# A four-layer attention kernel: VectorE operands moved into PSUM, layer norms moved to ScalarE, a root moved from GpSimd to VectorE, first loads issued from two engines

## What was changed

Five things change, and the two tables with them.

- **Recurrence.** `spread_values` writes the values one token later, and a product of the identity with the initial state fills column 0 of the same bank. DVE multiplies the bank by the keys in place (the keys get a column of ones in front) and scans from the bank into the state. The copy of the initial state is gone; the bank is freed after the scans, behind a drain.
- **Negated maxima.** In self and cross attention the maxima go to the first 8 columns of the tile's own score bank, and DVE's shift reads them there. The bank is freed after the shift, not after the masked product.
- **Layer norms.** ACT applies them (`s_norm`, two activations with a scale and a bias per partition), and POOL adds the 1e-5 and works out the bias, in three more small instructions.
- **Heads' norm.** Seed, Newton steps and the row product run on DVE instead of POOL. DVE, not ACT, takes y out of its bank and adds the bonus there, so that PE's centring has two products instead of four. The decay projections run as halves of 128 tokens.
- **First loads.** ACT issues `w_a` (in two halves), `vecs`, `ident` and the small constants; SP starts with `inT`. PE waits for `vecs` and `ident` instead of for the three prologues.
- `ORDER` and `BANKS` are other strings of nearly the same length.

```diff
@@ pe_b: spread_values, centring
-                        ins = pe.matmul(t[n][:, e * T:(e + 1) * T], spread[q, e, :], L.bv[q, m, :], start=True, stop=True)
...
+                        pe.matmul(tokens(t[n][:, e * T:(e + 1) * T])[:, :, 1:S], spread[q, e, :], tokens(L.bv[q, m, :])[:, :, 0:S - 1],
+                                  start=True, stop=True)
+                for n in range(2):
+                    i = i0 + n
+                    pe.matmul(t[n][:, :].rearrange("p (e b t) -> p e b t", e=2, b=G)[:, :, :, 0], ident[:, :], L.s0[:, m, 2 * i:2 * i + 2, :],
+                              start=True, stop=True).then_inc(bk.full_sem((g, "spread", m, i)), 1)
...
             for m in range(CT):
-                pe.matmul(t[:, m * T:(m + 1) * T], centre, L.bonus[:, m, :], start=True, stop=False)
-                ins = pe.matmul(t[:, m * T:(m + 1) * T], centre, L.yc[:, m, :], start=False, stop=True)
+                ins = pe.matmul(t[:, m * T:(m + 1) * T], centre, L.yc[:, m, :], start=True, stop=True)
@@ v_attention
-            def shift(j, src):
-                v.tensor_reduce(A.nmax[:, j, :], src, AX_X, ALU.max, negate=True)
+            def shift(j, src, nmax):
+                v.tensor_reduce(nmax, src, AX_X, ALU.max, negate=True)
                 v.drain()
-                return v.tensor_tensor(grid(A.probs[j]), src, A.nmax[:, j, :].unsqueeze(2).to_broadcast([P, n, S]), ALU.add)
+                v.tensor_tensor(grid(A.probs[j]), src, nmax.unsqueeze(2).to_broadcast([P, n, S]),
+                                ALU.add).then_inc(bk.free_sem((g, tag, "scores", j)), 1)
...
-                    shift(j, grid(A.probs[j])).then_inc(sig["shifted"].sem, 1)
+                    shift(j, grid(A.probs[j]), bk.tile((g, tag, "scores", j))[:, 0:n])
@@ v_b: steps, y, the root
-                v.tensor_copy(st[:, :, :, 0], L.s0[:, m, 2 * i:2 * i + 2, :])
-                src = bk.tile(key)[:, :].rearrange("p (e b t) -> p e b t", e=2, b=G)
-                kt = tokens(L.bk[:, m, :])
-                v.tensor_tensor(st[:, :, :, 1:S], src[:, :, :, 0:S - 1],
-                                kt[:, :, 0:S - 1].unsqueeze(1).to_broadcast([P, 2, G, S - 1]), ALU.mult).then_inc(bk.free_sem(key), 1)
+                kv = bk.tile(key)[:, :].rearrange("p (e b t) -> p e b t", e=2, b=G)
+                v.tensor_tensor(kv, kv, L.bk[:, m, :, 0:S].unsqueeze(1).to_broadcast([P, 2, G, S]), ALU.mult)
                 v.drain()
                 w = L.wS[:, m, :, :].rearrange("p b t -> p (b t)")
                 for e in range(2):
-                    s = st[:, e, :, :].rearrange("p b t -> p (b t)")
-                    ins = v.tensor_tensor_scan(s, w, s, 0.0, ALU.mult, ALU.add)
+                    ins = v.tensor_tensor_scan(st[:, e, :, :].rearrange("p b t -> p (b t)"), w, bk.tile(key)[:, e * T:(e + 1) * T], 0.0,
+                                               ALU.mult, ALU.add)
                 ins.then_inc(sig["scanned"].sem, 1)
+                v.drain().then_inc(bk.free_sem(key), 1)
...
+            key = (g, "y")
+            v.wait_ge(bk.full_sem(key), bk.full_at(key))
+            v.tensor_tensor(flat(L.yc[:, :, :]), bk.tile(key)[:, :], flat(L.bonus), ALU.add).then_inc(bk.free_sem(key), 1)
+            yield
...
+            v.tensor_scalar(r.bitcast(I32), var.bitcast(I32), -0.5, RSQRT_SEED, ALU.mult, ALU.add)
+            v.drain()
+            for _ in range(3):
+                v.tensor_tensor(t, r, r, ALU.mult)
+                v.drain()
+                v.scalar_tensor_tensor(t, t, -0.5, var, ALU.mult, ALU.mult)
+                v.drain()
+                v.scalar_tensor_tensor(r, t, 1.5, r, ALU.add, ALU.mult)
+                v.drain()
@@ layer norms: v_norm gone, s_norm new, p_rstd longer
+        def s_norm(s, g, tag, xn, x):
...
+            s.wait_ge(sig["rstd"].sem, sig["rstd"].at(g, NORM[tag]))
+            for tt in range(TT):
+                ins = s.activation(xn[:, tt, :], x[:, tt, :], ACT.Identity, scale=L.rstd[:, tt:tt + 1], bias=L.shift[:, tt:tt + 1])
+            ins.then_inc(sig["normed"].sem, 1)
...
+            ins = p.tensor_tensor(L.rstd[:, :], L.mv[:, :, 1], exponent[:, 0:1].to_broadcast([P, TT]), ALU.pow)
+            if tag != "l0":
                 p.drain()
-            p.tensor_tensor(L.rstd[:, :], L.mv[:, :, 1], exponent[:, 0:1].to_broadcast([P, TT]), ALU.pow).then_inc(sig["rstd"].sem, 1)
+                p.tensor_scalar(L.mv[:, :, 0], L.mv[:, :, 0], -1.0, None, ALU.mult)
+                p.drain()
+                ins = p.tensor_tensor(L.shift[:, :], L.mv[:, :, 0], L.rstd[:, :], ALU.mult)
```

More of the change, by code:

```diff
@@ L27 @@
 NL = 4
-ARENA = 7042
+ARENA = 7044
 NORM_AT = 7024
@@ L240, in __init__ @@
                 self.stats, self.mv, self.rstd = self.at(NORM_AT, TT, 6), self.at(NORM_AT + 12, TT, 2), self.arena[:, NORM_AT + 16:NORM_AT + 18]
+                self.shift = self.arena[:, NORM_AT + 18:NORM_AT + 20]
                 self.sumsq = self.stats[:, :, 0]
@@ L629, in pe_b @@
                     for ct in range(CT):
-                        ins = pe.matmul(t[64:128, 0:T], W["decay_w1"][:, ct, :], x(ct), start=(ct == 0), stop=(ct == CT - 1))
+                        for h in range(2):
+                            ins = pe.matmul(t[S * h:S * h + S, 0:P], W["decay_w1"][:, ct, :], x(ct)[:, P * h:P * h + P],
+                                            start=(ct == 0), stop=(ct == CT - 1))
                     ins.then_inc(bk.full_sem(key), 1)
@@ L1243, in s_b @@
             sig = L.sig
+            s_norm(s, g, "ln1", L.b_xn, L.x)
+            yield
             s_normT(s, g, "ln1", lambda ct: L.xaS[:, ct, :, 1:S + 1], "ln1_w", "ln1_b")
@@ L1288, in s_c @@
             sig = L.sig
+            s_norm(s, g, "ln2", L.c_xn, L.x)
+            yield
             s_normT(s, g, "ln2", lambda ct: L.xcS[:, ct, :, 1:S + 1], "ln2_w", "ln2_b")
@@ L1299, in s_c @@
             s.activation(flat(L.rr), bk.tile(key)[:, :], ACT.Tanh, scale=0.5).then_inc(bk.free_sem(key), 1)
+            yield
+            s_norm(s, g, "self", L.c_xn, L.x)
             yield
@@ L1313, in s_d @@
             yield
+            s_norm(s, g, "cross", L.d_xn, L.x)
+            yield
             s_normT(s, g, "cross", lambda ct: L.d_xnT[:, ct, :], "l2_ln2_s", "l2_ln2_b")
@@ L1336, in _ @@
         def _(s):
+            at = 4 * C
+            s.dma_start(wt["a"][:, 0:at], a["w_a"][:, 0:at]).then_inc(load["a"].sem, 16)
+            s.dma_start(vecs[:, :], a["vecs"]).then_inc(load["vecs"].sem, 16)
+            s.dma_start(ident[:, :], a["ident"]).then_inc(load["vecs"].sem, 16)
+            s.dma_start(wt["a"][:, at:], a["w_a"][:, at:]).then_inc(load["a_vo"].sem, 16)
+            s.dma_start(tgate[:, 0:1], a["gate"].partition_broadcast(P)).then_inc(load["consts"].sem, 16)
+            for j in range(2):
+                s.dma_start(self_m[64 * j:64 * j + 64, :], a["self_mask"]).then_inc(load["consts"].sem, 16)
+            s.dma_start(rows[:, :], a["rows"].partition_broadcast(P)).then_inc(load["rows"].sem, 16)
+            s.wait_ge(load["vecs"].sem, load["vecs"].at(0))
             s.wait_ge(load["consts"].sem, load["consts"].at(0))
@@ L1372, in p_attention @@
                 if step < PT_ and tag != "l3":
-                    key = (g, tag, "scores", step)
-                    p.wait_ge(bk.free_sem(key), bk.taken_at(key))
+                    p.wait_ge(sig["masked"].sem, sig["masked"].at(g, PART[tag] + step + 1))
                     if tag == "self":
@@ L1397, in p_a @@
             yield
+            if g < NL:
+                p.wait_ge(load["rows"].sem, load["rows"].at(0))
             p.wait_ge(sig["x_loaded"].sem, sig["x_loaded"].at(g, 1))
```

219 lines of the change are left out of this document (94 added, 125 removed).

## The computation

```python
# L0: cross attention over [ctx, x] (128 keys), RMS norm, gelu MLP, residual
attn = softmax(q @ k.T / 16 + mask0);  out = attn @ v @ out_w + out_b + x
x = gelu(rmsnorm(out) @ w1 + b1) @ w2 + b2 + x
# L1: recurrent mix (32 heads of 8), per batch and head, over the tokens t
xa = layernorm(x, ln1); five mixes of xa and the shifted xa -> w, r, k, v, g
out[t] = r[t] . (u * k[t] v[t]^T + s);   s = k[t] v[t]^T + w[t] * s
y = (out - mean_head) * rsqrt(var_head + 1e-5) * gn_w + gn_b
x = x + (y * silu(g)) @ Wo.T;  xc = layernorm(x, ln2)
x = x + sigmoid(xr2 @ fWr.T) * (relu(xk2 @ fWk.T) ** 2 @ fWv.T)
# L2: self attention (layernorm ln1), cross attention (ln2), gelu MLP (ln3)
scores = q @ k.T / 4;  scores = scores * mask - 10000 * (1 - mask);  softmax; ...
# L3: cross attention to layernorm(ctx), tanh gate
x = x + tanh(gate) * (softmax(q @ k.T / 4 + mask3) @ v @ Wo.T)
```

## The kernel as it stood

| | |
|---|---|
| median of 3 runs | 1115.88 us (1115.58, 1115.88, 1124.76) |
| the profiled execution | 1123.09 us, its span 1121.3 us |
| mean granted clock of PE | 0.957 of full speed |
| busy: PE | 1006.8 us, 90% of the span |
| busy: DVE | 817.9 us, 73% |
| busy: POOL | 567.8 us, 51% |
| busy: ACT | 555.1 us, 50% |

### Its profile

The page is one execution under the profiler, slowest core; times in us unless marked ns, Lnnn a source line. Parts: engine busy times, 40 slices in busy tenths (PEclk is TensorE's granted clock), DMA queues, the critical chain, the costliest instruction groups (busy, mean ns, idle before and its releaser), DMA issues.

```text
span 1121.3 us, 27159 instructions
## 1 busy us (share of the span) xinstructions
PE 1006.8 (90%) x10816; PEld 802.3 (72%) x10816; DVE 817.9 (73%) x1679; ACT 555.1 (50%) x1354; POOL 567.8 (51%) x634
## 2 busy tenths in 40 slices
PE   5868999998777889999999999999987978999997
PEld 3647877766556678888877877776665757878886
DVE  1233268879999888988546357569998999997675
ACT  2479573322223236546676875642222333756663
POOL 1354155557565565554344354456655655664331
PEclk9979999989979899999999999999996988999999
DMA  8501000000000000000101010010000000000001
GB/s 345 212 2 25 25 25 1 25 0 1 1 1 1 2 31 1 32 32 2 52 22 45 10 38 23 3 25 1 1 1 1 1 2 12 2 13 12 12 2 40
DMA packets 28172, 30.35 MB, mean 27 GB/s; under 512 B 16528, under 2 KB 24976, under 8 KB 27280
## 3 DMA queue, kind: packets, MB, share of 16 engines
q1 hardware_dynamic: 28048, 28.63, 7.7%
HBM read 26.52 MB, written 2.10 MB: 26 GB/s over the span
## 4 chain that ended last, share of the span: by engine, by line
PE 56%; DVE 21%; DVEq 10%; issue 5%; POOL 3%; ACT 2%; POOLq 2%; ACTq 1%; DMA 1%; SPq 0%
PE bank L489 7%; PE bank L501 7%; PE bank L363 6%; PE bank L375 6%; PE bank L396 6%; PE bank L388 4%; DVEq L1006 3%; DVEq L864 3%; PE bank L520 3%; DVE lane L1010 3%; DVE lane L865 2%; PE bank L452 2%; PE bank L529 2%; DVE lane L809 2%; PE bank L432 2%
## 5 line engine op out<-in xcount | busy, mean ns | idle before, releaser
L1365 POOL TENSOR_TENSOR lane<-lane 128x512 f32<-128x512 f32 x160 | 166.6, 1047 | 220.8 <-DVE lane L884 126.2
L1164 ACT COPY lane<-bank 128x512 f32<-128x512 f32 x240 | 135.9, 587 | 216.7 <-PE bank L363 82.6
L363 PE MATMUL bank<-ident,lane 128*128 128x128 f32 x896 | 135.1, 287 | 26.0 <-DVE lane L809 15.4
L363 PEld LDWEIGHTS bank<-ident,lane 128*128 128x128 f32 x896 | 106.6, 146 | 53.2 <-DVE lane L809 18.5
L1433 POOL TENSOR_TENSOR lane<-lane 128x512 f32<-128x512 f32 x64 | 83.6, 1311 | 87.1 <-DVE lane L1010 87.1
L1010 DVE TENSOR_TENSOR_SCAN lane<-lane 128x256 f32<-128x256 f32 x128 | 99.9, 821 | 5.8
L1228 ACT ACTIVATE lane<-bank,lane 128x128 f32<-128x128 f32 x256 | 91.0, 374 | 25.9 <-DVE lane L934 24.7
L1186 ACT ACTIVATE lane<-lane 128x512 f32<-128x512 f32 x96 | 60.6, 635 | 72.9 <-DVE lane L865 72.5
L1146 ACT ACTIVATE lane<-bank,vecs 128x256 f32<-128x256 f32 x112 | 55.8, 552 | 73.1 <-PE bank L363 72.6
L1351 POOL TENSOR_TENSOR lane<-lane,scalars 128x2 f32<-128x2 f32 x56 | 41.2, 736 | 73.5 <-DVE lane L801 70.6
L882 DVE TENSOR_REDUCE lane<-lane 128x8 f32<-128x512 f32 x96 | 64.7, 674 | 11.6 <-ACT lane L1186 11.3
(11 more groups left out here) (157 smaller groups left out, 2293.1 us busy)
## 6 DMA issues: line engine op xcount, KB each, us to landing
lane<-in_inT SPq DMA_DIRECT2D x16, 256.0 KB, 5.2
lane<-in_x SPq DMA_DIRECT2D x16, 256.0 KB, 2.8
w_d<-in_w_d SPq DMA_DIRECT2D x1, 3072.0 KB, 24.6
w_am<-in_w_am SPq DMA_DIRECT2D x1, 2048.0 KB, 11.3
lane<-in_inT SPq DMA_DIRECT2D x16, 128.0 KB, 3.0
lane<-in_ctx SPq DMA_DIRECT2D x8, 256.0 KB, 2.7
out_x<-lane SPq DMA_DIRECT2D x8, 256.0 KB, 2.2
w_c<-in_w_c SPq DMA_DIRECT2D x1, 1792.0 KB, 15.6
```

What stands on the lines that cost most here:

```text
L363: ins = pe.transpose(t[:, i * P:(i + 1) * P], src, ident[:, :])
L1164: s.copy(out, src).then_inc(bk.free_sem(key), 1)
L1365: p.tensor_tensor(q, q, den.unsqueeze(2).to_broadcast([P, n, 512 // n]), ALU.mult).then_inc(sig["normal"].sem, 1)
```

## Forecast, written ahead of the run

PE bound 560 to 710 us; in the two crowded stretches DVE was fullest and PE waited on DVE's norm and POOL's root. Terms: -45 DVE, -5 start, +3 PE, sum -47: 1069 us on the median, range 1015 to 1110.

## Measured

The edit saved 5.4% of the run time.

The changed kernel takes 1057.72 us in the median of four runs (1054.90 to 1059.87), the kernel before 1116.34 in the runs beside it: a ratio of 0.946, 95% interval 0.941 to 0.951. The forecast was 1069, within 1015 to 1110. The profiled execution took 1057.86 us, its span 1056.1, the mean granted clock is 0.969. Between later sets of runs the kernel before moved from 1116.3 to 1120.7 us, so differences under some 5 us between kernels of different sets are not told apart.

The account below looks back on a forecast made before the run.

Parts of the forecast that it names:

- DVE, taken away: Norms, copies, 1e-5 and standing time of scans and shifts leave DVE: 140.5 us, plus 7 for drains.
- DVE, added: DVE gains the root at 44 us, y and bonus 5.5, new drains 10; POOL blocking the root adds at most 102.
- The start: Reordered first loads let PE start at 6.5 us instead of 11.65: a gain of 5 us, bounds 3 and 7.
- PE: Centring and decay save PE time, identity products and broken-up spread add some: +3 us on the path, between -14 and +17.
- the 0.13 named as a sign of error: On PE, identity products taking more than 0.13 us a pass would show the prediction wrong.
- ACT, POOL, y, banks: ACT gains 53 us of norms and has room; POOL loses 59, gains about 36; waits for y and banks priced at 0.
- What that is worth: About 51 of DVE's 88 us lie in the two crowded stretches; at nine tenths worth 45 us, bounds 15 and 75.
- The root's latency "worth nothing": At the heads' norm, the root shortens from 7.4 us on POOL to some 5.5 on DVE, worth nothing in time.
- standing time that moves to the root: Rival: POOL blocks the root's instructions on DVE as it did the scans, only the start is left: 1111 us; chance 0.10.
- banks and broken runs: Rivals: PE waits for longer-held score banks, 1149 us, chance 0.08; non-contiguous bank writes double the spread, 1088, chance 0.09.
- PE is all that is left: Rival: PE fills the crowded stretches and its clock stays up, 445 us instead of 540: 1019 us; chance 0.13.

Follow-up runs that it names:

- E2: Changed kernel with the recurrence's product written to SBUF and the scans reading it there, bank still held to their end: 1076.7 us, ratio 0.961.
- E3: Changed kernel with the negated maxima of self and cross attention in SBUF again, score bank still held until the shift ends: 1082.4 us, ratio 0.965.
- E4: Changed kernel with the first loads issued by SP in the old order, w_a in one piece: 1061.4 us, ratio 0.948.
- E1: Changed kernel with the identity's products moved behind both calls of the spread at 13 of 16 places: 1054.5 us, ratio 0.942.
- run 408: Not a follow-up run or kernel: 256 columns written to the bank in one contiguous run, with a mean of 408 ns.
- E9: Nearly all the changed kernel's parts under the old tables, maxima in SBUF, decay unsplit: 1140.7 us, ratio 1.019 to the kernel before.
- E6: Changed kernel with the root's seed, Newton steps and row product back on POOL: 1090.8 us, ratio 0.975.
- E11: Kernel before with only the root's Newton steps and row product moved to DVE, old tables: 1139.2 us, ratio 1.017.
- E8: Changed kernel's new tables with nearly all parts undone; y on DVE, halved decay, 1e-5 on POOL and longer-held score banks stay: 1166.7 us, ratio 1.042.
- E5: Changed kernel with the layer norms applied by DVE again, where ACT's began in the trace: 1091.0 us, ratio 0.974.
- E12: Changed kernel with merged spread, a root of seven small instructions instead of nine, and no drain behind the scans: 1040.4 us, ratio 0.930.
- E10: Changed kernel with one Newton step instead of three in the root, less exact: 1055.3 us, ratio 0.942.
- E7: Changed kernel with six Newton steps instead of three in the root on DVE: 1083.9 us, ratio 0.968.

## Looking back

### Why the prediction was right, and where it was not

The direction and the range held; the time was 11 us lower than forecast. The terms of the sum went as follows.

- **DVE, taken away: right.** Scans lost 19.0 us (priced 16.5), shifts 24.4 (24.3); norms, copies and the 1e-5 are gone. E2 and E3 show that the source alone does it. The rows against the page that the prediction weighed (the Trainium skill, "VectorE: DVE Perf Modes", TRN2 errata) were borne out: a scan takes 660 ns at best from a bank and 658 from SBUF, where the page's fixed costs would make an estimated 65 ns more.
- **DVE, added: right, at the lower bound.** The eight roots take 3.7 to 4.7 us each, 32 together (priced 44, from below 32); the upper bound of 134 is out. y is 5.4 (5.5). The drains cost 14, not 10. Busy time came to 718 against some 735.
- **The start: 4, not 5.** PE's first product starts at 7.6 us, not 6.5: `ident` was overlooked, the third issue of ACT. That these 4 us are kept in the time is not shown (E4).
- **PE: mis-sized.** +3 was taken, with +17 as the upper end. Measured: 13.8 + 20.4 - 11.0 - 6.6 = 16.6 us, at that upper end. A pass of the identity takes 0.16 us (20.4 / 128), above the 0.13 named as a sign of error. And it was priced "on the path": E1, which takes 17 us of PE's work away and gains 3, shows that most of it is not.
- **ACT, POOL, y, banks: right.** The norms take 52.4 us on ACT (53); PE never waits for a bank of the maxima or for `y` by more than 1 us. The broken runs in the bank cost nothing: 252 columns in runs of 63 have a mean of 413 ns, 256 in one run 408, and E1 has sixteen in 1.15 us as before. The Trainium skill's sentence on non-contiguous access ("PSUM — Partial Sum Buffer", Specifications) does not show in these matmuls. The identity's products, which write every 64th element, show it neither way: in E1 eight passes take 1.06 us and their weight loads 0.97 of it.
- **"What that is worth": the step that failed.** It took 51 us of DVE's relief in the crowded stretches at nine tenths, as if a microsecond of DVE had one price there whatever the order. By that rate (45 us for 88) E9's 76 us of relief would be worth 39; PE's idle time fell by 7 and the time rose. E6 has less on DVE and more time. E11 and E6 give the same move opposite signs. The reading that fits all of these is that PE lacks the next thing in a fixed order, and that an order fits the durations it was laid for: most parts without tables 1141 (E9), tables with few parts 1167 (E8), neither 1116 to 1121, both 1058. The new parts are worth 109 us under the new tables (E8 against the changed kernel) and nothing under the old ones (E9 against the kernel before, or level with it by the estimate there). So the gain of 58 us belongs to parts and tables together and cannot be split into a share for each. That the order, and not the places where E8 and E9 put the moved steps, makes all of this difference was not shown.
- **The root's latency "worth nothing": wrong under the new order.** The chain from the 1e-5 to the row product took 7.2 to 10.2 us a group before and takes 3.7 to 4.7 now; E6 charges 33 us for undoing the move.
- **Luck in the number.** Undoing one thing at a time costs 19 (E2), 25 (E3), 4 (E4), 33 (E5) and 33 us (E6), together 114, twice the gain of 58; so the terms do not add up, and a sum of them that comes within 11 us owes something to chance.

Of the rivals, standing time that moves to the root is out (0.23 us an instruction), banks and broken runs too. What "PE is all that is left" says of the stretches came nearest: PE is busy 518 of 540 us in them and its clock is up. Its time did not: corrected for PE's 17 us in place of 3 it gives 1019 + 14 = 1033, and the kernel lies 25 above it. E1 speaks against taking it as the whole truth.

What stays open: how much a table laid out anew for one part alone would give, what E8 and E9 would take with their moved steps at better places, and why E12's edits gave back most of their price where E1 and E10 did not.

### What to carry to other kernels

Under a fixed order of steps, undoing a part measures the part and the misfit of the order together: run both other corners before a gain is credited to an edit. Work that grew on DVE cost between six tenths of what it takes (E5) and more than all of it (E7), on an engine with a third of its time idle; work that shrank gave little (E1, E10) or some three quarters (E12), so a change of durations asks for a new order. And a busy share tells where to look, not what a microsecond is worth; the span, split into the busy and the idle time of the busiest engine, shows what an edit reached.

### What the runs showed of the hardware

- A scan or a shift with one input in a bank does not stand behind POOL: 660/675/689 ns (shortest, median, longest) for the scan and 686/689/689 for the shift, where both inputs in SBUF gave up to 1690 and 1680.
- A full-array product of 8 columns between products on quarters of the array costs more than its own 0.16 us a pass: the quarters no longer run four at a time (1.12 us for eight passes, 1.15 for sixteen in E1). An idle 0.33 us stands in the weight loads before its weights, behind which PE's products run on.
- A drain that frees a bank behind two scans delays the next instruction by 0.22 us (0.14 after instead of 0.08 before their end; medians over the 64 places).
